# Routing of a two-layer decoder: choices taken per batch beside the logits, tile counts summed on TensorE, one-hot rows in 32 instructions

## The edit

Four parts. `logit_phase` transposes straight from `x_all` without the copy `xb`, its loops over batches are written out, and VectorE takes `max` and `max_index` of each batch one and two batches behind its logits. In `place_phase` the totals per expert come from one product with a column sum `chosen16`, and the running counts over tiles are accumulated by 16 products in PSUM in place of the log-step sums on VectorE. The owner steps move ahead of the placing. The one-hot rows are made by 32 instructions of 128 columns in groups of 8, and the two scaled copies of `tile_hot` go to GpSimd and ScalarE.

```diff
@@ -1994,18 +1994,17 @@
                 c_norm.vector_moments(nc, dve, last_base)
-def logit_phase(nc, a, g, tag, w, r, x_rows, load_rest=None):
+def logit_phase(nc, a, g, tag, w, r, top8, index, x_rows, load_rest=None):
     with ExitStack() as stack:
         core = Core(nc, stack)
-        xb = core.sb(f"{tag}_xb", [P, 2, QT, D])
...
@@ -2021,13 +2020,16 @@
             @block.tensor
             def _(pe):
+                def rows(i, t):
+                    at = (i // STEP * QT + t) * D
+                    return g.x_all[:, at:at + D]
                 def front(i, s):
-                    pe.wait_ge(xb_ready, i + STEP)
                     wait_reuse(pe, xT_ready, i - STEP)
                     for k in range(KC):
                         for t in range(QT):
                             last = nc.tensor.transpose(xT_banks[s][:, k * S + t * P:k * S + (t + 1) * P],
-                                                       xb[:, s, t, k * P:(k + 1) * P], g.ident[:, :])
+                                                       rows(i, t)[:, k * P:(k + 1) * P], g.ident[:, :])
                     last.then_inc(xT_ps, STEP)
                 def middle(i, s):
@@ -2062,8 +2064,7 @@
                         middle(i + (1 + s) * STEP, 1 - s)
                         back(i + s * STEP, s)
-                two(0)
-                with pe.Fori(2 * STEP, (B - 4) * STEP + 1, 2 * STEP) as i:
+                for i in range(0, (B - 2) * STEP, 2 * STEP):
                     two(i)
                 middle((B - 1) * STEP, 1)
                 for s in range(2):
@@ -2095,18 +2096,12 @@
                         front(i + (2 + s) * STEP, s)
                         back(i + (1 + s) * STEP, 1 - s)
-                two(0)
...
             @block.vector
             def _(dve):
-                def take(i, s):
-                    wait_reuse(dve, xT_ps, i - STEP)
-                    nc.vector.tensor_copy(xb[:, s, :, :].rearrange("p t c -> p (t c)"), batch_of(g.x_all, i))\
-                        .then_inc(xb_ready, STEP)
                 def result(i, s):
                     dve.wait_ge(logit_ps, i + STEP)
                     step_e = QT * E // STEP
@@ -2118,38 +2113,46 @@
                         nc.vector.tensor_tensor(out, src, spread(w.rb2[:, :], QT, 1), ALU.add)\
                             .then_inc(logit_ready, STEP)
-                def two(i):
-                    for s in range(2):
-                        take(i + (3 + s) * STEP, 1 - s)
-                        result(i + s * STEP, s)
-                for b in range(3):
-                    take(b * STEP, b % 2)
+                def highest(b):
+                    dve.wait_ge(logit_ready, (b + 1) * STEP)
+                    dve.sem_inc(carrier, 1)
+                    for t in range(b * QT, (b + 1) * QT):
+                        last = nc.vector.max(top8[:, t, :], r.logits[:, t, :])
+                    last.then_inc(top_ready, 1)
+                def found(b):
+                    dve.wait_ge(top_ready, b + 1)
+                    dve.sem_inc(carrier, 1)
+                    for t in range(b * QT, (b + 1) * QT):
+                        nc.vector.max_index(index[:, t, :], top8[:, t, :], r.logits[:, t, :])
                 if w.rb2 is not None:
                     dve.wait_ge(w.loaded, w.loads)
-                two(0)
-                with dve.Fori(2 * STEP, (B - 6) * STEP + 1, 2 * STEP) as i:
-                    two(i)
-                take((B - 1) * STEP, 1)
-                for b in range(B - 4, B):
+                for b in range(B):
                     result(b * STEP, b % 2)
-def place_phase(nc, g, tag, r, sums, weight_rows):
+                    if b > 0:
+                        highest(b - 1)
+                    if b > 1:
+                        found(b - 2)
+                highest(B - 1)
+                found(B - 2)
+                found(B - 1)
+def place_phase(nc, g, tag, r, top8, index, sums, weight_rows):
     with ExitStack() as stack:
         core = Core(nc, stack)
-        top8 = core.sb(f"{tag}_top8", [P, NT, 8])
-        index = core.sb(f"{tag}_index", [P, NT, 8], U32)
         choice = core.sb(f"{tag}_choice", [P, NT, TOPK])
         gap = core.sb(f"{tag}_gap", [P, 3, NT])
         hot = core.sb(f"{tag}_hot", [P, TOPK, NT, E])
         hot16 = core.sb(f"{tag}_hot16", [P, NT * E], BF16)
-        total = core.sb(f"{tag}_total", [P, 2, NT, E])
-        count = core.sb(f"{tag}_count", [P, NT, E])
+        chosen = core.sb(f"{tag}_chosen", [P, E])
+        chosen16 = core.sb(f"{tag}_chosen16", [P, E], BF16)
+        iota16 = core.sb(f"{tag}_iota16", [P, P], BF16)
...
+        sum_bank, total_bank, token_bank, weight_bank = (core.ps(f"{tag}_{n}") for n in ("sum", "tot", "tok", "wb"))
...
+        GROUP = TOPK * NT // 4
...
             @block.gpsimd
             def _(pool):
                 nc.gpsimd.memset(nothing[:, :], 0.0).then_inc(nothing_ready, 1)
+                nc.gpsimd.tensor_copy(iota16[:, :], g.iota[:, :]).then_inc(iota_ready, 1)
                 if r.layer == 1:
                     for b in range(B):
                         rows = g.x_all[:, b * QT * D:(b + 1) * QT * D]
                         nc.gpsimd.tensor_tensor(rows, rows, rows, ALU.add).then_inc(doubled, 1)
+                pool.wait_ge(tile_ready, 1)
+                nc.gpsimd.tensor_tensor(tile_hot[:, 0, :, :], tile_hot[:, 2, :, :],
+                                        spread(g.iota[:, 0:TOPK * NT], ROUTED, 2), ALU.mult).then_inc(scaled_ready, 1)
             @block.sync
             def _(sp):
@@ -2200,16 +2208,22 @@
             @block.tensor
             def _(pe):
                 pe.wait_ge(hot_ready, 1)
-                nc.tensor.matmul(sum_bank[:, 0:NT * E], g.before16[:, :], hot16[:, :], start=True, stop=True)
-                nc.tensor.matmul(sum_bank[:, NT * E:2 * NT * E], g.ones16[:, :], hot16[:, :],
-                                 start=True, stop=True).then_inc(count_ps, 1)
+                nc.tensor.matmul(total_bank[:, 0:E], g.ones16[:, :], chosen16[:, :], start=True, stop=True)\
+                    .then_inc(total_ps, 1)
+                nc.tensor.matmul(sum_bank[:, 0:NT * E], g.before16[:, :], hot16[:, :], start=True, stop=False)
+                for t in range(1, NT):
+                    last = nc.tensor.matmul(sum_bank[:, t * E:NT * E], g.ones16[:, :], hot16[:, 0:(NT - t) * E],
+                                            start=False, stop=t == NT - 1)
+                last.then_inc(count_ps, 1)
                 pe.wait_ge(weights_ready, 1)
                 nc.tensor.transpose(weight_bank[0:TOPK * NT, 0:P], r.weights[:, :], g.ident[:, :])\
                     .then_inc(weights_ps, 1)
-                pe.wait_ge(placed_ready, 1)
+                pe.wait_ge(scaled_ready, 2)
                 for n in range(TOPK * NT):
+                    if n % GROUP == 0:
+                        pe.wait_ge(row_ready, n // GROUP + 1)
                     last = nc.tensor.matmul(token_bank[:, 0:3 * ROUTED], row_hot[:, n, :], tile_hot[:, :, n, :],
                                             start=n == 0, stop=n == TOPK * NT - 1)
                 last.then_inc(token_ps, 1)
@@ -2221,6 +2235,9 @@
                 act.wait_ge(weights_ps, 1)
                 nc.scalar.activation(weightsT[:, :], weight_bank[0:TOPK * NT, 0:P], ACT.Copy)\
                     .then_inc(weightsT_ready, 1)
+                act.wait_ge(tile_ready, 1)
+                nc.scalar.activation(tile_hot[:, 1, :, :], tile_hot[:, 2, :, :], ACT.Copy, scale=g.row[:, 0:1])\
+                    .then_inc(scaled_ready, 1)
             @block.vector
             def _(dve):
@@ -2232,41 +2249,27 @@
                     instruction.then_inc(v, 1)
                     dve.wait_ge(v, done[0])
-                for t in range(NT):
-                    last = nc.vector.max(top8[:, t, :], r.logits[:, t, :])
-                step(last)
-                step(nc.vector.tensor_tensor(gap[:, 0, :], top8[:, :, 1], top8[:, :, 0], ALU.subtract))
-                for t in range(NT):
-                    last = nc.vector.max_index(index[:, t, :], top8[:, t, :], r.logits[:, t, :])
-                step(last)
+                nc.vector.tensor_tensor(gap[:, 0, :], top8[:, :, 1], top8[:, :, 0], ALU.subtract).then_inc(v, 1)
+                done[0] += 1
                 step(nc.vector.tensor_copy(choice[:, :, :], index[:, :, 0:TOPK]))
                 for k in range(TOPK):
                     last = nc.vector.tensor_tensor(hot[:, k, :, :], spread(choice[:, :, k], E, 2),
                                                    spread(g.iota[:, 0:E], NT, 1), ALU.is_equal)
                 step(last)
-                nc.vector.tensor_tensor(hot16[:, :], hot[:, 0, :, :].rearrange("p t e -> p (t e)"),
-                                        hot[:, 1, :, :].rearrange("p t e -> p (t e)"), ALU.add)\
-                    .then_inc(hot_ready, 1)
+                step(nc.vector.tensor_tensor(hot16[:, :], hot[:, 0, :, :].rearrange("p t e -> p (t e)"),
```

(75 more changed lines are left out.)

## The computation

```python
logits = jnp.einsum('bsd,ed->bse', x, w_router)
top_vals, top_idx = jax.lax.top_k(logits, 2)
router_weights = jax.nn.softmax(top_vals, axis=-1)
up = jnp.einsum('eud,bsd->bseu', w_up, x) + b_up
h = jax.nn.gelu(up, approximate=False)
down = jnp.einsum('edu,bseu->bsed', w_down, h) + b_down
sel = jnp.take_along_axis(down, top_idx[..., None], axis=2)
return jnp.einsum('bskd,bsk->bsd', sel, router_weights)
```

## The kernel as it stood

| what | value |
|---|---|
| time, median of 3 runs | 2154.29 us (2153.15 to 2154.52) |
| time of the profiled execution, its span | 2146.79 us, 2145.0 us |
| mean granted TensorE clock | 0.847 |
| busy: TensorE, VectorE, ScalarE, GpSimd | 73%, 63%, 40%, 39% |
| layer 0, first copy of a batch to first transpose | 400.37 to 400.85 us |
| layer 0, last logits evicted | starts at 418.27 us, takes 0.17 us |
| layer 0, `place_phase`, first to last VectorE start | 419.19 to 443.84 us |
| layer 0, experts' owner steps L2314 to L2318 | start at 439.22, 439.73, 440.24, 440.46 us |
| layer 1, `place_phase`, first to last VectorE start | 1764.41 to 1796.08 us |

### One profiled run, no edit

The page is one execution under the profiler, slowest core; times in us unless marked ns, Lnnn a source line. Parts: engine busy times, 40 slices in busy tenths (PEclk is TensorE's granted clock), DMA queues, the critical chain, the costliest instruction groups (busy, mean ns, idle before and its releaser), DMA issues. The chain is left out here.

```text
span 2145.0 us, 38131 instructions
## 1 busy us (share of the span) xinstructions
PE 1575.7 (73%) x9276; PEld 1031.3 (48%) x9277; DVE 1354.2 (63%) x4435; ACT 848.7 (40%) x1806; POOL 826.3 (39%) x1069
## 2 busy tenths in 40 slices
PE   5979999569999957856565756565644364999995
PEld 4855555446676633433333333333332252766673
DVE  2544544444444423899999999999999725444443
ACT  1214444112222213657575757575755421222222
POOL 1331111025555523234535353535453422555554
PEclk9999999779999976877787778787766576999997
DMA  7400000412122233000000000000030052222123
GB/s 262 156 5 11 11 10 6 160 37 34 32 34 33 32 93 118 6 1 7 1 6 0 6 0 6 0 6 0 6 118 1 1 202 72 34 32 34 32 33 94
DMA packets 68005, 92.85 MB, mean 43 GB/s; under 512 B 8306, under 2 KB 60404, under 8 KB 67380
## 3 DMA queue, kind: packets, MB, share of 16 engines
q1 hardware_dynamic: 45460, 66.19, 9.0%
q0 software_dynamic: 17472, 20.50, 6.0%
q10 hardware_dynamic: 4960, 4.99, 0.8%
HBM read 70.65 MB, written 21.01 MB: 43 GB/s over the span
## 5 line engine op out<-in xcount | busy, mean ns | idle before, releaser
L1455 PE MATMUL c_t<-ident,c_prob 128*128 128x128 f32 x512 | 111.7, 356 | 320.7 <-POOL c_prob L1250 318.4
L1250 POOL TENSOR_TENSOR c_prob<-w_up,c_prob 128x512 f32<-128x512 f32 x128 | 162.4, 1268 | 442.0 <-ACT c_prob L1811 442.0
L1942 DVE MATCH_REPLACE8 w_up<-c_top,w_up 128x256 f32<-128x256 f32 x768 | 308.5, 409 | 0.2 <-issue 0.2
L1938 DVE MAX8 c_top<-w_up 128x8 f32<-128x256 f32 x768 | 286.2, 414 | 0.8 <-DVE c_top L1938 0.2
L2475 PE MATMUL e_u<-w_up,e_xgT 128*128 x624 | 284.9, 600 | 1.9 <-DVE e_xgT L2557 1.4
L2496 PE MATMUL e_yb<-w_down,e_hidT 128*128 x1248 | 282.5, 379 | 1.1 <-DVE e_hidT L2565 1.1
L1455 PEld LDWEIGHTS c_t<-ident,c_prob 128*128 128x128 f32 x512 | 72.0, 177 | 363.5 <-POOL c_prob L1250 308.7
L2496 PEld LDWEIGHTS e_yb<-w_down,e_hidT 128*128 128x128 f32 x1248 | 231.2, 190 | 30.7 <-issue 2.5
L2525 ACT ACTIVATE e_hid<-e_raw 128x512 f32<-128x512 f32 x156 | 98.3, 630 | 274.2 <-DVE e_raw L2577 274.2
L2577 DVE TENSOR_TENSOR e_raw<-e_u,r_bias_up 128x512 f32<-128x512 f32 x156 | 107.9, 692 | 153.3 <-PE e_u L2475 153.3
L1811 ACT ACTIVATE c_prob<-w_up,c_neg_max 128x256 f32<-128x256 f32 x256 | 115.9, 500 | 214.8 <-DVE w_up L1942 214.8
(11 more groups left out here) (325 smaller groups left out, 3007.1 us busy)
## 6 DMA issues: line engine op xcount, KB each, us to landing
w_up<-in_L_up SPq DMA_DIRECT2D x16, 1024.0 KB, 13.8
w_down<-in_L_down SPq DMA_DIRECT2D x16, 1024.0 KB, 12.2
r_bias_up<-in_L_b_up SPq DMA_DIRECT2D x2, 4096.0 KB, 18.5
c_cT<-in_ctxT SPq DMA_DIRECT2D x16, 256.0 KB, 2.7
x_rows<-x_all SPq DMA_DIRECT2D x2, 2048.0 KB, 8.8
sums<-x_all SPq DMA_DIRECT2D x2, 2048.0 KB, 8.1
x_all<-in_x ACTq DMA_DIRECT2D x1, 2048.0 KB, 13.4
e_bias_down<-in_L_b_down SPq DMA_DIRECT2D x2, 1024.0 KB, 4.6
```

The source lines that it names most:

```text
L1250: nc.gpsimd.tensor_tensor(prob[:, u % 2, :, :], kept[:, u % 2, :, :], prob[:, u % 2, :, :], ALU.subtract).then_inc(c_p_ready, 1)
L1455: last = nc.tensor.transpose(t_bank[:, c:c + P], prob[:, u % 2, h, kt * P:(kt + 1) * P], g.ident[:, :])
L1938: nc.vector.max(top8[:, u % 2, h, r, :], src[h]).then_inc(top_step, 1)
L1942: last = nc.vector.match_replace(rest[:, u % 2, h, :], top8[:, u % 2, h, r, :], src[h], NEG)
```

## Timing with the edit

Change in run time: -0.64%.

The changed kernel took 2141.39 us (median of 6 runs, 2133.33 to 2144.95), the kernel before 2154.41 us (6 runs, 2153.15 to 2159.11). The ratio is 0.9936 with a 95% interval of 0.992 to 0.9952, which is 10 to 17 us less; the medians are 13.0 us apart.

A forecast was written before the change was run, and what follows sets the result against it. The prediction took VectorE to bound the routing phases, with the experts waiting on it. Layer 0's gain of 6.1 us and layer 1's 4.4 us sum to 10.5 us, giving 2143.8 us, range 2138 to 2149.

The forecast's parts named there:

- the choices in layer 1: Layer 1's maxima and searches: maxima already hidden, only searches of 2.5 us leave, 1.0 us stays exposed; 1.4 us gained.
- The choices in layer 0: Layer 0's maxima and index searches, 3.75 us, move beside the logits; 1.0 us stays exposed, so 2.7 us go.
- The dropped batch copy: Start of layer 0's logits: dropping the first batch copy gives 0.4 us.
- The counts: Cast to tile counts in each layer: 3.77 us becomes 2.3, 1.5 us less; two additions further down save 0.6 us.
- The rows: One-hot rows to reading of the products, each layer: 11.0 us becomes 8.7, 2.3 us less, at 0.1 us per row instruction.
- the collision: The 32 VectorE row instructions stand still behind GpSimd's scaled copy of 2.5 to 3 us.
- The owner steps: Steps hidden behind TensorE's products come onto the chain for 1.4 us; against two dropped additions, 0.8 us lost per layer.
- the forecast's other case: If VectorE does not stand still, TensorE's products after GpSimd's copy set the end; 2 to 3 us more would go.
- the step that failed: Layer 1's place phase: GpSimd's doubling still blocks VectorE's two-input steps for 8 us; the layer gains 4.4 us in all.
- The forecast's way to slower: Row instructions cost 0.2 us each and experts run longer at the lower TensorE clock: 2160 us; chance of slower 0.04.

## Looking back

### Why the prediction was right, and where it was not

**The main cause.** The kernel is faster because VectorE's chain of small routing steps, which the experts of either layer wait for, became shorter. That chain, from VectorE's first start in the place phase to the experts' first index copy, went from 25.66 to 20.13 us in layer 0 and from 32.97 to 25.74 us in layer 1. With the new logit stage alone, which takes the choices beside the logits, it was 22.23 and 28.04 us; with the tile counts on TensorE as well it was 19.97 and 25.64 us; the one-hot rows in 32 instructions, together with the owner steps moved ahead, added 0.1 to 0.2 us. So of the 12.8 us in the two place phases the choices are 8.4, the counts 4.7, and the rows cost 0.3. Of the 8.4 us, 2.4 come back at the end of the two logit stages, where the last batch's choices now lie, so that the choices are worth about 6 us and the counts 4.7. This division rests on the traces; the whole times are too rough to show it: the kernel with the choices alone took 2143.2 us, and the changed kernel beside it 2142.42, against 2153.43.

**The sum.** 10.5 us were forecast and 13.0 measured, with 10.3 to 17.2 us inside the interval of the ratio. The traces account for 11.1 us. From the last normalization before the routing to the experts' first index copy, layer 1 takes 61.58 us instead of 67.58. Layer 0 takes 45.10 us instead of 50.18, where 50.18 is from a kernel with the old layer 0 whose TensorE had the low clock as the change's had. The profile of the kernel before had the high clock for some 4 us there and shows 47.01 us, so between these two profiles layer 0 gives only 1.9 us, which with layer 1's 6.0 makes 7.9 of the 8.0 us between their spans (2145.0 and 2137.0 us). The 1.9 us between 11.1 and 13.0 are inside the uncertainty; no stretch shows them.

That the sum came so near is in part luck: two of its terms were off by 2 us and more, in opposite directions. Over both layers the rows with the owner steps were put 2.1 us too high, and the choices in layer 1 were put 2.4 us too low. Layer 0 was forecast at 6.1 us and gave 5.1, layer 1 at 4.4 and gave 6.0.

**The choices in layer 0: right.** Taking 3.75 us of maxima and searches off, with 1.0 us of the last batches left exposed, was to give 2.7 us. Measured are 3.4 us off the phase and 1.2 us more at the end of the logits, so 2.2 us. The dropped batch copy was put at 0.4 us; the first logits came 0.5 us sooner (7.17 us after the last normalization instead of 7.67 at the same clock). Between the first and the last logits nothing changed: 15.68 us at the low clock with the old stage and with the new.

**The counts: right.** 1.5 us from the cast to the tile counts and 0.6 us for two additions were forecast, 2.1 us together; 2.3 and 2.4 us were measured.

**The rows: the collision was right, a term was mis-sized.** The step said that the 32 row instructions stand still behind GpSimd's scaled copy, put at 2.8 us in the sum, and then take 0.1 us each. The copy took 2.28 us, and one row instruction of each layer took 2.33 us where the others took 0.24 us. With the copy made by VectorE no row instruction took over 0.25 us, which shows the collision. But they follow each other at 0.165 us (5.29 us for 32), not 0.1: a duration for 1248 columns was scaled down to 128 with too little for the start of each instruction. The stretch from the slots to the products took 9.81 us instead of the forecast 8.7, and gave 1.2 us instead of 2.3. The owner steps, put at 1.4 us and 1.35 us in the trace, used that up; the forecast had left 0.9 us a layer. With the small instructions, the moved copies and the moved owner steps all undone the kernel took 2139.61 us and its place phases were 0.1 to 0.2 us shorter. Since VectorE did stand still, the forecast's other case, 2 to 3 us more for rows that do not wait, did not come.

The Trainium skill says in "SBUF — State Buffer", under "Who interferes with whom", that VectorE in a mode that uses both port pairs contends with GpSimd, and that the second to start waits for the whole instruction of the first. The row instruction of 2.33 us beside a copy of 2.28 us agrees, though the two began within 0.02 us of each other and no row of the trace names the mode. The 6.96 us that one VectorE instruction stood beside GpSimd's doublings of 1.0 us each, in the kernel before, do not agree: they are seven instructions and not one.

**Layer 1: the step that failed.** The forecast let the doubling block VectorE's two-input steps for its whole 8 us, as it had blocked one before for 6.96 us. So it counted only the searches as saved, 1.4 us after the exposed share, and 4.4 us in all. (It put the searches at 2.5 us, which less 1.0 is 1.5; the trace has 2.3 us. Neither matters here.) In the changed kernel, VectorE's steps beside the doubling waited for about one GpSimd instruction each (2.13 us for two, 1.01 us, 0.96 us), and got on to the middle of the tile counts. With the new logit stage alone layer 1's place phase fell by 4.9 us, of which 1.2 come back at the end of the logits: 3.8 us where 1.4 were forecast. That made the layer 6.0 us, although the rows gave less than forecast. The stall is the doubling's: with the doubling on ScalarE instead, the kernel before took 5.9 us less (2147.25 us against 2153.1), its stalled instruction took 0.19 us, and its layer 1 place phase took 25.89 us, as layer 0's. With the same edit the changed kernel has 20.12 us there, so that the change is worth 5.8 us of the place phase in each layer. The 1.5 us that it gained beyond that in layer 1 is work that now gets done during the doubling.

The forecast's way to slower, rows of 0.2 us each and experts at a lower clock, did not come: at 0.165 us the rows were between that and the forecast, and the mean granted clock was 0.847 in the profiles of both kernels.

### What to carry to other kernels

Work that waits only for its own batch belongs beside that batch, where its engine has idle time there as VectorE had beside the logits, even if it has to be taken in small pieces: only the last batch's share (1.2 of 3.75 us here) stays on the chain. Before one wide VectorE instruction is split into many small ones for another engine to follow, their rate has to be measured: 32 of 128 columns cost 5.29 us against 4.43 us for one of 4096, and the 1.2 us that following gained were spent by moving four hidden steps (1.35 us) onto the chain. Before giving a piece to GpSimd, see what VectorE does at that moment: what is a copy of 1.46 us on VectorE became a wait of 2.33 us on it, and a doubling that nothing on the chain needed cost the chain 5.6 to 7.1 us until ScalarE made it.

### What the runs showed of the hardware that was not expected

A VectorE instruction of 16 columns that started 1.1 us into GpSimd's row of eight doublings stood until the last had ended, 6.96 us. In the five profiles of kernels that have the choices beside the logits and the doubling on GpSimd, the first step beside the row began within 0.1 us of its start, and the steps that were held up, one-input ones of 8 and 32 columns too, passed after about one GpSimd instruction each. The stretched steps include a one-input TENSOR_SCALAR of 8 columns (0.96 us instead of 0.17); a reduction of 128 columns (0.38 us) and a reciprocal of 16 (0.25 us) were not stretched. What decides between waiting for one instruction and for seven was not isolated.

TensorE's granted clock for 4 us in the first half of layer 0's logits was near 2.4 GHz in one of eight profiles and 1.2 GHz in the seven others, one with the old logit stage and six with the new. TensorE had been idle before for 6.26 us in both profiles with the old stage, the high one and the low one, and for 5.78 us in the six others. The higher clock is worth 2.5 us between the first and the last logits (13.15 us against 15.68), and such differences may be part of why executions of one kernel spread over 12 us and more; the rest of that spread was not traced.
